# Routed expert tiles turned by TensorE and ScalarE in place of a transposing DMA

## The edit

The input tile is loaded as it lies (128 rows of 1024 values) into a new buffer `xin`. TensorE turns it with eight 128x128 transposes into a PSUM buffer `p_turn` between the up product of the tile ahead of it and the down product of the tile before that one, and ScalarE copies `p_turn` (128x1024) to `xT`, behind its cast of the hidden values. The gate product waits for that copy. The load of tile i+2 is released by the turn of tile i.

```diff
--- before.py
+++ after.py
@@ -2049,6 +2049,7 @@
 
     NQ = len(W_PARTS)
     EARLY_UNITS = 2 + EARLY
+    xin = [sb(st, f"xin{n}", [P, 2 * D], F16) for n in range(2)]
     xT = [sb(st, f"sxT{n}", [P, 2, KB, P], F16) for n in range(2)]
     silu = sb(st, "ssilu", [P, EI], F32)
     hid = sb(st, "shid", [P, EI], F32)
@@ -2067,14 +2068,15 @@
     late_w = [w[:, (AT_UNIT + n) * 2 * WC:(AT_UNIT + n + 1) * 2 * WC].rearrange("p (h c) -> p h c", h=2) for n in range(2)]
     gathered = w[:, 0:2 * NT * D * 2].bitcast(F32).rearrange("p (t s d) -> p t s d", s=2, d=D)
 
+    p_turn = ps(st, "s_turn", [P, 2 * D], F16)
     p_hid = ps(st, "s_hid", [P, 2, EB, P], F16)
     p_gate = [ps(st, f"s_gate{n}", [P, S], F32) for n in range(2)]
     p_up = [ps(st, f"s_up{n}", [P, S], F32) for n in range(2)]
     p_down = [ps(st, f"s_down{n}", [P, D], F32) for n in range(2)]
 
-    names = ("const", "xina", "xinb", "gate", "up", "silu", "hid", "hh", "hl", "hidT", "hT", "down", "y", "sta", "stb",
+    names = ("const", "xina", "xinb", "turn", "xT", "gate", "up", "silu", "hid", "hh", "hl", "hidT", "hT", "down", "y", "sta", "stb",
              "ga", "gb", "gc", "gd", "sum", "out", "pool", "wa", "wb", "dve", "pre", "lu", "lv", "ld0", "ld1")
-    (e_const, e_xina, e_xinb, e_gate, e_up, e_silu, e_hid, e_hh, e_hl, e_hidT, e_hT, e_down, e_y, e_sta, e_stb,
+    (e_const, e_xina, e_xinb, e_turn, e_xT, e_gate, e_up, e_silu, e_hid, e_hh, e_hl, e_hidT, e_hT, e_down, e_y, e_sta, e_stb,
      e_ga, e_gb, e_gc, e_gd, e_sum, e_out, e_pool, e_wa, e_wb, e_dve, e_pre, e_lu, e_lv, e_ld0, e_ld1) = (sem("e_" + n) for n in names)
     e_w = (e_wa, e_wb)
     e_xin, e_stored, e_gathered = (e_xina, e_xinb), (e_sta, e_stb), (e_ga, e_gb, e_gc, e_gd)
@@ -2103,12 +2105,8 @@
     with nc.Block() as block:
         @block.sync
         def _(sp):
-            def load(i, n):
-
-                sp.dma_start_transpose(xT[n][:].rearrange("p h k t -> p (h k) t"), tile_of(in_d, i)).then_inc(e_xin[n], 16)
-
             for n in range(2):
-                load(n, n)
+                sp.dma_start(xin[n][:], in_d[n]).then_inc(e_xin[n], 16)
             sp.dma_start(first_gate[:], shared_d[0, :, :, G0:U0]).then_inc(e_pre, 16)
 
             def store(r, n):
@@ -2119,9 +2117,9 @@
             def body(r, n):
                 i = 2 * r + n
                 if not last(r):
-                    sp.wait_ge(e_up, i + 1)
+                    sp.wait_ge(e_turn, i + 1)
                     if not (isinstance(r, int) and i + 2 >= TILES):
-                        load(i + 2, n)
+                        sp.dma_start(xin[n][:], tile_of(in_d, i + 2)).then_inc(e_xin[n], 16)
                 if n:
                     store(r, 0)
                 elif not first(r):
@@ -2221,6 +2219,8 @@
                 if not (first(r) and n == 0):
                     act.wait_ge(e_hidT, i)
                 nc.scalar.copy(hidr[:, 0, :], hid[:]).then_inc(e_hh, 1)
+                if not last(r):
+                    turned(i + 1, 1 - n)
 
             def hidden_turned(r, n):
                 i = 2 * r + n
@@ -2231,6 +2231,12 @@
                     ins = nc.scalar.copy(hT[n][0:rr, :, m0:m1, :], p_hid[0:rr, :, m0:m1, :])
                 ins.then_inc(e_hT, 1)
 
+            def turned(i, n):
+                act.wait_ge(e_turn, i + 1)
+                need(act, e_up, i - 1)
+                nc.scalar.copy(xT[n][:].rearrange("p h k t -> p (h k t)"), p_turn[:]).then_inc(e_xT, 1)
+
+            turned(0, 0)
             all_tiles(act, body)
             hidden_turned(PAIRS_OF_TILES, 0)
 
@@ -2260,6 +2266,14 @@
                 return nc.values_load(expert_of[0:1, i:i + 1] if isinstance(i, int) else expert_of[0:1, bass.ds(i, 1)],
                                       engines=[mybir.EngineType.PE], min_val=0, max_val=EXPERTS - 1,
                                       skip_runtime_bounds_check_because="counts of experts, clamped to the last on chip")
+
+            def turn(r, n):
+                i = 2 * r + n
+                pe.wait_ge(e_xin[n], 16 * (r + 1))
+                need(pe, e_xT, i)
+                for c in range(2 * KB):
+                    mm = nc.tensor.transpose(p_turn[:, c * P:(c + 1) * P], xin[n][:, c * P:(c + 1) * P], identh[:])
+                mm.then_inc(e_turn, 1)
 
             def product(r, n, e, at, bank, done, free):
 
@@ -2298,16 +2312,19 @@
             def body(r, n):
                 i = 2 * r + n
                 e = expert(i)
-                pe.wait_ge(e_xin[n], 16 * (r + 1))
+                pe.wait_ge(e_xT, i + 1)
                 pe.wait_ge(m_wl, NQ * e + NQ * 3)
                 product(r, n, e, G0, p_gate, e_gate, e_silu)
                 before = None if first(r) and n == 0 else (r, 0) if n else (r - 1, 1)
                 if before:
                     turn_hidden(*before)
                 product(r, n, e, U0, p_up, e_up, e_hid)
+                if not last(r):
+                    turn(r + n, 1 - n)
                 if before:
                     down(*before)
 
+            turn(0, 0)
             all_tiles(pe, body)
             turn_hidden(PAIRS_OF_TILES, 0)
             down(PAIRS_OF_TILES, 0)
```

## The program it belongs to

```python
logits = x @ router_w.T
topk_w, topk_idx = jax.lax.top_k(jax.nn.softmax(logits), TOP_K)      # 2 of 8 experts
topk_w = topk_w / jnp.sum(topk_w, axis=-1, keepdims=True)
# for each expert, weighted by combine (x: 2048 x 512, gw and uw: 512 x 352, dw: 352 x 512)
out = jax.nn.silu(x @ gw) * (x @ uw) @ dw
...
shared = jax.nn.silu(x @ s_gate_w + s_gate_b) * (x @ s_up_w + s_up_b) @ s_down_w + s_down_b
return (moe_out + shared).reshape(b, s, h)
```

## Where the time went without the edit

| | before |
|---|---|
| median of 3 runs | 1282.86 us (1282.72 to 1284.82) |
| the profiled execution's own time | 1284.82 us |
| its span | 1283.2 us |
| mean granted TensorE clock, share of full speed | 0.937 |
| TensorE matmuls busy (PE) | 1083.9 us, 84% |
| VectorE busy (DVE) | 750.2 us, 58% |
| ScalarE busy (ACT) | 630.0 us, 49% |
| GpSimd busy (POOL) | 460.7 us, 36% |
| PE busy, 961 to 1135 us | 161.59 of 174 us |
| PE busy, 1135 to 1209 us | 71.18 of 74 us |

### One profiled run, no edit

How to read it: one execution, slowest core, us unless ns; L and a number is a source line. 1 busy time by engine, 2 the same in 40 slices (tenths; PEclk the granted TensorE clock), 3 DMA queues, 4 the chain that set the end, 5 groups by cost and what they waited for, 6 DMA issues and landing times. The chain is left out here.

```text
span 1283.2 us, 18448 instructions
## 1 busy us (share of the span) xinstructions
PE 1083.9 (84%) x5798; PEld 507.5 (40%) x5799; DVE 750.2 (58%) x1420; ACT 630.0 (49%) x971; POOL 460.7 (36%) x503
## 2 busy tenths in 40 slices
PE   0567798898689999999999947789989999889894
PEld 0333444454324234334322214344445565555441
DVE  6889877665776666566556246644333534443255
ACT  6888887786225765565566715421112222222220
POOL 1101433322300332332233320243607888882072
PEclk9987899999859999999999967879999999999998
DMA  9125800000201112111111012102557655553485
GB/s 330 63 99 147 321 1 2 1 1 1 66 26 55 37 33 69 31 35 35 30 35 31 19 53 72 66 1 82 192 202 170 170 161 162 145 148 92 148 279 174
DMA packets 106220, 121.35 MB, mean 95 GB/s; under 512 B 57556, under 2 KB 71252, under 8 KB 105640
## 3 DMA queue, kind: packets, MB, share of 16 engines
q1 hardware_dynamic: 96600, 88.38, 22.6%
q0 software_dynamic: 9264, 31.92, 7.7%
q10 hardware_dynamic: 288, 0.20, 0.1%
HBM read 63.59 MB, written 38.65 MB: 80 GB/s over the span
## 5 line engine op out<-in xcount | busy, mean ns | idle before, releaser
L1240 ACT ACTIVATE prob<-p_col,mask_col,any_key 128x512 f32<-128x512 f32 x256 | 185.8, 778 | 110.2 <-PE p_col L1371 108.8
L1438 DVE CUSTOM_DVE_ANT_0 ajunk<-p_row,mask_row 128x512 bf16<-128x512 f32 x256 | 166.8, 685 | 74.5 <-PE p_row L1321 74.4
L1334 PE MATMUL p_out<-prob,v 128*64 128x512 f32 x512 | 139.0, 621 | 0.1
L1321 PE MATMUL p_row<-ks,early_place 99*128 99x512 f16 x256 | 103.4, 408 | 13.2 <-DVE top L1438 10.3
L1160 POOL TENSOR_TENSOR o<-sum_a,rec 32x512 f32<-32x512 f32 x30 | 38.0, 1265 | 194.7 <-DMA rec<-inv_d 192.6
L1371 PE MATMUL p_col<-early_place,ks 101*128 101x512 f16 x256 | 95.8, 387 | 0.7 <-ACT prob L1240 0.3
L2272 PE MATMUL s_gate<-mw,sxT 128*128 x468 | 79.4, 321 | 12.0 <-DMA sxT<-x_slots 6.3
L2356 DVE SCALAR_TENSOR_TENSOR shid<-s_up,ssilu 128x352 f32<-128x352 f32 x39 | 20.5, 524 | 117.6 <-PE s_up L2272 117.6
L2294 PE MATMUL s_down<-mw,shT 128*128 (+1 forms) x351 | 82.2, 379 | 1.1 <-ACT shT L2231 1.1
L2215 ACT ACTIVATE ssilu<-s_gate 128x352 f32<-128x352 f32 x39 | 18.1, 464 | 132.1 <-PE s_gate L2272 132.1
L2272 PE MATMUL s_up<-mw,sxT 128*128 x468 | 77.0, 315 | 0.0
(11 more groups left out here) (315 smaller groups left out, 2132.1 us busy)
## 6 DMA issues: line engine op xcount, KB each, us to landing
x_slots<-nought SPq DMA_DIRECT2D x3, 3328.0 KB, 20.7
y_slots<-y SPq DMA_DIRECT2D x39, 256.0 KB, 2.0
early_place<-in_ctx SPq DMA_DIRECT2D x8, 1024.0 KB, 5.7
mstg<-in_L_ffn_gate_w POOLq DMA_DIRECT2D x7, 704.0 KB, 5.3
mstg<-in_L_ffn_up_w POOLq DMA_DIRECT2D x7, 704.0 KB, 5.1
x<-in_x SPq DMA_DIRECT2D x4, 1024.0 KB, 7.2
w<-in_L_ffn_w SPq DMA_DIRECT2D x1, 4096.0 KB, 18.2
w<-in_L_ffn_w SPq DMA_DIRECT2D x4, 1024.0 KB, 4.7
```

What stands on the lines that cost most here:

```text
L1240: nc.scalar.activation(prob[s % 4][:, c, :], p_col[c][:], ACT.Exp, bias=mask_col[:, b, k:k + 1], scale=any_key[:, b:b + 1]).then_inc(t_exp, 1)
L1321: nc.tensor.matmul(p_row[g % 2][:], qs[0:ROWS_R, j, g, t * P:(t + 1) * P], ks[b % 2][0:ROWS_R, g, :], start=True, stop=True).then_inc(t_ro ...
L1334: mm = nc.tensor.matmul(p_out[pr][c * 2 * DH:(c + 1) * 2 * DH, :], v1[b % 2][:, k, g, :], prob[n % 4][:, c, :], start=(k == 0), stop=(k == ...
L1438: nc.vector.tensor_tensor_reduce(junk[:, g % 2, :], p_row[g % 2][:], mask_row[:, blk // HPG, :], 1.0, -3e38, ALU.add, ALU.max, top[blk % 2 ...
```

## Expected

The prediction took TensorE, almost without gaps, to set the pace of the routed expert stage. Its terms, 16.7 + 6 - 5.7 - 5 = +12 us, gave 1295 us, between 1288 and 1303, with chance 0.92 for slower.

## Timing with the edit

Run time went up by 1.0%.

| | before | after |
|---|---|---|
| median | 1282.95 us (1282.72 to 1284.82) | 1295.11 us (1292.68 to 1299.21) |
| ratio | | 1.010, 95% interval 1.0076 to 1.0125 |
| span of the profiled execution | 1283.2 us | 1297.6 us |
| first tile load to the first gate matmul | 3.62 us | 5.10 us |
| first gate matmul of tile 0 to that of tile 38 | 240.89 us | 253.98 us |

The kernel became 12.2 us slower by the medians. The profiled execution of after (1299.26 us) is at the slow end of its range, and the one of before started this stage late (957.79 us, after at 956.15 us), so the two traces are compared by stretches of the stage and not by their spans. The three last rows are differences of start times in the timelines. The pitch of the tiles is the time from the first gate matmul of one tile to that of the next.

A forecast was written before the change was run, and what follows sets the result against it.

The forecast's parts named there:

- TensorE sets the pace, so eight transposes a tile are paid in full: Routed expert stage: eight added transposes take about 0.44 us in each of 38 tiles, 16.7 us in all.
- The gate product waits some 0.15 us for ScalarE's copy: Before each gate product: TensorE waits 0.15 us more for the 1.01 us copy, about 6 us over 38 tiles.
- TensorE's lateness takes up its waits for weights: Routed expert stage: TensorE comes later, so its waits for the next expert's split weights vanish, giving back 5.7 us.
- Most of the waits for the low part of the hidden values: Routed expert stage: with TensorE later, most of these 7.2 us of waits vanish, giving back say 5 us.
- The first tile costs the same either way: Stage start: a transfer, a turn and a copy cost about the same as the 3.6 us transposing transfer they replace.
- The removed transfers buy little: Input loads: removing 39 transposing transfers buys little, as TensorE works through the tiles while the next input lands.
- The rival named in the forecast: GpSimd's weight loads: without transposing transfers weights come earlier, stage ends some 3 us sooner, 1280 us; chance of faster 0.05.

## Afterwards

### Why the prediction was right

It forecast 1295 us, within 1288 to 1303, and 1295.11 us were measured. The main cause of the 12.2 us is work added to TensorE's own course in every tile: an undisturbed tile went from 5.86 us to 6.43 or 6.52 us, 22.1 us over 36 tiles, of which 0.45 us a tile are the eight transposes and 0.12 to 0.21 us the wait for ScalarE's copy. Idle time that TensorE had before gave 10.0 us back, and the start of the stage took 2.5 us more. The terms of the forecast, one by one:

**TensorE sets the pace, so eight transposes a tile are paid in full: the size held, the path only in part.** With the eight transposes alone added to the kernel before, its load still transposing, the undisturbed tile took 6.31 us, 0.45 us more, where the forecast had scaled 0.44 us from six transposes in 0.33 us. But up to tile 27 the kernel before was held by GpSimd's split of the weights: the chain that ended last runs through GpSimd from 958.74 us, the first of its weight loads, until tile 27 starts at 1135.79 us, and in the changed kernel through TensorE from the first tile. Ahead of tile 27 the added work and the later start cost 7.7 us net; in the eleven tiles behind it, where hardly anything is given back, they cost 7.0 us. The transposes are the largest term, and yet alone they lengthened the stage by 6.2 us only, and the median by 3.3 us (0.4 to 5.8 us); they had already used up 8 of the 10 us that came back.

**The gate product waits some 0.15 us for ScalarE's copy: held in size, incomplete in its reason.** The tile with the whole change took 6.43 or 6.52 us, 0.12 to 0.21 us beyond the turns. The forecast took the copy's end for the cause. It is the copy and what TensorE's sequencer does only after the wait for it: with one more register operation there the tile took 6.53 or 6.62 us, and with that same operation but the weights' wait put ahead of the copy's wait 6.33 or 6.42 us, 0.02 to 0.11 us beyond the turns.

**TensorE's lateness takes up its waits for weights: held, with 7.75 us for the 5.7 forecast.** The kernel before had two tiles 9.74 and 9.73 us behind their forerunners, held by GpSimd's split. Both delays went away with the change. When every tile of the kernel before used expert 0 and none waited for the split, it took 1275.81 us against 1283.16 us (ratio 0.9952, 0.9911 to 0.9992): TensorE was indeed idle in this time. The forecast read only the waits listed; the intervals between tiles show the whole price.

**Most of the waits for the low part of the hidden values, which VectorE makes by a subtraction, vanish, 5 of 7.2 us: too much.** These waits of TensorE fell from 7.2 to 4.2 us, by the intervals 2.3 us in all. They depend on two things: how far behind the up product the hidden values are turned, and whether VectorE's subtraction meets GpSimd's split. It took 0.53 us when GpSimd was idle and up to 4.78 us beside it, 1522 ns on average before and 1715 ns after. With the turns alone the waits nearly vanished (1.0 us); with turn and copy moved ahead of the up product they were 14.2 us, and the kernel took 1301.02 us although its undisturbed tile was shorter, 6.31 us. So the place of the turns, behind the up product, lends the low part some 0.4 us; what remains goes with how the tiles happen to fall against GpSimd's instructions, which no run varied alone. The Trainium skill, "GPSIMD Engine Reference", section 1, says that GpSimd's SBUF interfaces are shared with VectorE and contend with its instructions that have two SBUF inputs. The trace agrees: this subtraction has two (4.67 us beside the split, 0.53 us without it), and VectorE's product of the silu with the up product, which reads one of its inputs from PSUM, took 525 ns on average over all 39 tiles of the changed kernel and never over 526 ns, although it overlapped the split in 24 of them.

**The first tile costs the same either way: wrong.** The first gate matmul came 5.10 us after the first load, and 3.62 us before: the load landed sooner (2.55 us, not 3.28 us), but turn (1.01 us, after 3.76 us of idle TensorE and with a granted clock of 0.58 from 956 to 962 us, near the level of 1.2 GHz) and copy (1.01 us) follow it:

```profile
958.84 1.01 PE L2275 MATMUL s_turn<-sidenth,xin 128*128 128x128 f16 x8 [3.76 <-DMA xin<-x_slots]
...
961.25 3.70 PE L2286 MATMUL s_gate<-mw,sxT 128*128 x12 [1.40 <-ACT sxT L2237]
```

The first two intervals took another 1.0 us.

**The removed transfers buy little: held, but the sign was open.** With the transposing loads alone replaced by plain ones the kernel was slower, 1.0034 times (1.0011 to 1.0057), 1287.14 us. GpSimd's first weights landed after 8.3 us, not 5.4 us, so its split started 2.8 us later and TensorE waited 9.9 us for weights, not 5.7 us. The rival named in the forecast, that the transposing transfers slow the weights and the stage ends some 3 us sooner without them, is refuted by this: it went the other way. In the trace of the changed kernel no wait for weights shows, as TensorE comes later than they do.

That the forecast fell within 0.1 us of the median is in part luck. In the traces 22.1 us of added work (forecast 22.7) and 2.5 us at the start (forecast 0), less 10.0 us given back (forecast 10.7), are 14.6 us, 2.6 us more than the 12 us forecast, nearly all of it the start. Within what is given back two misses cancel, the weights 2 us too small and the low part 2.7 us too large. The two profiled executions were 14.4 us apart, the medians 12.2 us; the rest is no more than the scatter of the executions (1292.68 to 1299.21 us) and stays unassigned.

### What to carry to other kernels

Where one engine is nearly without gaps, work moved onto it is paid for tile by tile, and what comes back is bounded by the idle time that it had: read the intervals between the same product of successive tiles, not only the list of waits. A busy engine need not be the one that sets the end: here TensorE waited for weights only twice, and yet GpSimd set the end of the first 27 tiles. Follow the chain that ended last. Where an engine waits for a late result, put register work and waits that are already met ahead of that wait, and keep in mind that an instruction's place is also the time that it lends to others. A transfer that looks removable may be holding back its neighbours in a useful order: try the removal alone.

### What the runs showed of the hardware

- Eight 128x128 transposes of f16 went through TensorE 55 ns apart (0.44 us for eight), each with a record of 219 ns, and the granted clock stayed at 1.00, the level of 2.4 GHz, from 1000 to 1215 us of the changed kernel. The Trainium skill, "TensorE: Matmul & The Clock Gate", part 4, gives 275 to 390 ns for one of bf16 and says that transposes do not raise the clock. The record's length is below that range, the rate is five times better than 275 ns, and as matmuls stand all around them these runs say nothing on the second point.
- VectorE's subtraction of 128x352 f32, with both inputs in SBUF, took 0.53 us alone and up to 4.86 us beside GpSimd's split of the weights, and whenever it was longer than 0.54 us (175 times in eight traces) it ended 0.37 to 0.39 us after the end of an instruction of the split. VectorE's two other instructions of a tile, which read PSUM, kept their 0.53 and 0.69 us in every trace.
- A register operation between the end of a wait and the matmul cost 0.1 us a tile (6.43 or 6.52 to 6.53 or 6.62 us), and nothing that shows where TensorE had no wait there (5.86 us with and without it).
- A transposing load of 256 KB landed later than a plain one (median over the 39 tiles 3.4 us in the kernel before and 2.7 us in the one after) and kept SyncE for longer (2.71 us for two, against 0.83 us). GpSimd's first 704 KB of weights, issued 0.94 or 0.95 us after the first tile load in every trace, landed sooner with transposing loads (5.4 to 5.9 us against 6.9 to 8.9 us); by then only one transposing load had been issued, but two plain ones and 704 KB of the shared expert. Which of the two decides was not tried.
